# Edge layers of a graph network: inverse roots by GpSimd's power operation, and one PSUM copy moved to VectorE

### Which function is being tuned?

```python
h = jnp.maximum(_layernorm(x, axis=-1), 0.0)
x = x + _L0_gnn_ref(h, edge_index, edge_attr_32, ...)  # gated messages, segment_sum over dst, update, layer norm
h = jnp.maximum(_layernorm(x, axis=-1), 0.0)
x = x + _L1_gnn_ref(h, ..., edge_attr_96, src, dst)    # messages from h[src] and h[dst], segment_sum, update
h = jnp.maximum(_layernorm(x, axis=-1), 0.0)
x = x + _L2_gnn_ref(h, edge_index, ...)                # mean over the neighbours
h = jnp.maximum(_layernorm(x, axis=-1), 0.0)
x = x + _L3_gnn_ref(h, src, dst, ...)                  # three graph convolutions

def _layernorm(x, axis=-1, eps=1e-05):
    m = jnp.mean(x, axis=axis, keepdims=True)
    v = jnp.var(x, axis=axis, keepdims=True)
    return (x - m) / jnp.sqrt(v + eps)
```

### What was edited?

In both edge layers the inverse roots are computed by GpSimd: a new stage `powers` there, four groups behind its gathers, forms the variance and the negated mean, raises the variance to the power -0.5, and multiplies. These are four operations in `e0` and five in `e1`, where one more multiplies by a mask. VectorE's stage `roots_of` leaves both layers; the other stages keep `roots`. In `e0` VectorE copies the turned own rows out of PSUM (`own_rows`), the first stage of its list, and ScalarE's `evac_d` is gone. Waits are added on VectorE so that statistics and `yx` aren't overwritten early, and a helper's bound for stages that run past the last group is rewritten.

```diff
+POWER = 4
+POWER_LAG = 4
@@ gpsimd
+            nc.gpsimd.memset(power[:], -0.5)
...
-                pipelined(pool, EG, [(edge_gather, 0)])
+                def powers(g):
+                    w = (3 if ph is e0 else 2) * G
+                    b, before = g.at(3), (POWER if ph is e0 else POWER + 1) * g.j
+                    stats = mv[:, b, :, :, :].rearrange("p q c f -> p (q c) f")[:, 0:w, :]
+                    r = rstd[:, b, :, :].rearrange("p q c -> p (q c)")[:, 0:w]
+                    states = [(ph["norm"], g.j - 2), (ph["mx"], g.j + 1)]
+                    if ph is e0:
+                        states += [(ph["norm_y"], g.j - 6), (ph["my"], g.j - 3)]
+                    for count, value in states:
+                        need(pool, count, value if g.turn is not None else min(value, EG))
+                        pool.sem_inc(pool_turn, 1)
+                    need(pool, ph["root"], before)
+                    pool.sem_inc(pool_turn, 1)
+                    nc.gpsimd.tensor_scalar(pool_var[:, 0:w], stats[:, :, 2], 1.0 / D, EPS, ALU.mult, ALU.add)\
+                        .then_inc(ph["root"].sem, 1)
+                    nc.gpsimd.tensor_scalar(less[:, 0:w], stats[:, :, 1], -1.0, None, ALU.mult).then_inc(ph["root"].sem, 1)
+                    need(pool, ph["root"], before + 2)
+                    nc.gpsimd.tensor_tensor(r, pool_var[:, 0:w], power[:, 0:w], ALU.pow).then_inc(ph["root"].sem, 1)
+                    need(pool, ph["root"], before + 3)
+                    if ph is e1:
+                        nc.gpsimd.tensor_tensor(rstd[:, b, 1, :], rstd[:, b, 1, :], is_last[:, bass.ds(g.j * G, G)], ALU.mult)\
+                            .then_inc(ph["root"].sem, 1)
+                        need(pool, ph["root"], before + 4)
+                    nc.gpsimd.tensor_tensor(nmr[:, b, :, :].rearrange("p q c -> p (q c)")[:, 0:w], less[:, 0:w], r, ALU.mult)\
+                        .then_inc(ph["root"].sem, 1)
+
+                pipelined(pool, EG, [(edge_gather, 0), (powers, POWER_LAG, EG + (4 if ph is e0 else 0))])
@@ scalar
-                def evac_d(g):
-                    need(act, ph["tr"], g.j + 1)
-                    need(act, ph["z"], g.j - 5)
-                    nc.scalar.activation(hdT[0:D, g.at(6), :], bank[1][0:D, :], ACT.Copy).then_inc(ph["evac"].sem, 1)
...
-                    pipelined(act, EG, [(evac_d, 1), (update_act, 3), (hidden, 1), (edge_y, 4), (half_gate, 1),
+                    pipelined(act, EG, [(update_act, 3), (hidden, 1), (edge_y, 4), (half_gate, 1),
                                         (norms, 0), (evac_s, 0)])
@@ vector
+                    need(dve, ph["root"], (POWER if first else POWER + 1) * (g.j - 2))
+                    dve.sem_inc(dve_turn, 1)
                     pair_stats(xs[:, g.at(6), :, :], mv[:, g.at(3), 0, :, :])
...
+                def own_rows(g):
+                    need(dve, ph["tr"], g.j + 1)
+                    need(dve, ph["z"], g.j - 5)
+                    dve.sem_inc(dve_turn, 1)
+                    nc.vector.tensor_copy(hdT[0:D, g.at(6), :], bank[1][0:D, :]).then_inc(ph["evac"].sem, 1)
...
                 def moments_y(g):
+                    need(dve, ph["root"], POWER * (g.j + 2))
+                    dve.sem_inc(dve_turn, 1)
...
-                    stages = [(new_y, 4), (edge_moments, 0), (moments_y, 4), (times_g(ph), 5), (times_gate, 2), (new_x, 5),
-                              (sums, 2), (with_b, 0), (of_round, 0, EG + 4)]
+                    stages = [(own_rows, 1), (new_y, 4), (edge_moments, 0), (moments_y, 4), (times_g(ph), 5), (times_gate, 2), (new_x, 5),
+                              (sums, 2), (with_b, 0)]
...
-                    stages = [(spread, 2), (times_drop, 3), (home_x, 2), (new_x, 5), (edge_moments, 0), (of_round, 0), (sums, 3)]
+                    stages = [(spread, 2), (times_drop, 3), (home_x, 2), (new_x, 5), (edge_moments, 0), (sums, 3)]
```

More of the change, by code:

```diff
@@ L104, in pipelined @@
     most = max(stage[1] for stage in stages)
-    last = max([n + most] + [stage[2] for stage in stages if len(stage) > 2])
+    last = max([n + most] + [stage[1] + stage[2] for stage in stages if len(stage) > 2])
     first = (most + 2 * UNROLL - 1) // UNROLL * UNROLL
@@ L110, in step @@
         for stage, lag, *always in stages:
-            if g.turn is not None or (always and g.c < always[0]) or (not always and 0 <= g.c - lag < n):
+            if g.turn is not None or 0 <= g.c - lag < (always[0] if always else n):
                 stage(g.shift(-lag))
@@ L243, in build @@
         sq = sb("sq", [P, 2, 3 * G])
+        pool_var = sb("pool_var", [P, 3 * G])
+        less = sb("less", [P, 3 * G])
+        power = sb("power", [P, 3 * G])
         res = sb("res", [P, 2, 3 * G])
@@ L859, in standard @@
                 b = g.shift(lag).at(3)
-                need(act, ph["root"], ROOT * (g.j + lag + 1))
+                need(act, ph["root"], (ROOT if ph is dn else POWER) * (g.j + lag + 1))
                 need(act, ph["yx"], g.j - 1)
@@ L906, in norms @@
                 def norms(g):
-                    need(act, ph["root"], (ROOT if first else ROOT + 1) * (g.j + 1))
+                    need(act, ph["root"], (POWER if first else POWER + 1) * (g.j + 1))
                     need(act, ph["tr_s"], g.j - 2)
@@ L1423, in times @@
                     dve.sem_inc(dve_turn, 1)
+                    if ph is not dn:
+                        need(dve, ph["xr"], g.j)
                     nc.vector.tensor_tensor(yx[:], yg[:, g.at(2), :, :], wide(rows[:, 0, :]), ALU.mult)\
@@ L1591, in home_x @@
                         .then_inc(ph["fin_h"].sem, 1)
[L1593 to L1597, removed]
                 if not first:
@@ L1604, in _ @@
                     end_pass()
-                of_round = roots_of(ph, edge_state, not first, 3 if first else 2)
                 if first:
                     sums = sums_of(ph, lambda g: msgT[:, g.at(2), :], ph["msg"], D, ph["z"])
-                    stages = [(new_y, 4), (edge_moments, 0), (moments_y, 4), (times_g(ph), 5), (times_gate, 2), (new_x, 5),
-                              (sums, 2), (with_b, 0), (of_round, 0, EG + 4)]
+                    stages = [(own_rows, 1), (new_y, 4), (edge_moments, 0), (moments_y, 4), (times_g(ph), 5), (times_gate, 2), (new_x, 5),
+                              (sums, 2), (with_b, 0)]
                 else:
                     sums = sums_of(ph, lambda g: msgT[:, g.at(2), :], ph["msg"], D, ph["z"])
-                    stages = [(spread, 2), (times_drop, 3), (home_x, 2), (new_x, 5), (edge_moments, 0), (of_round, 0), (sums, 3)]
+                    stages = [(spread, 2), (times_drop, 3), (home_x, 2), (new_x, 5), (edge_moments, 0), (sums, 3)]
                 pipelined(dve, EG, stages)
```

### Where does the old version spend its time?

The page is one execution under the profiler, slowest core; times in us unless marked ns, Lnnn a source line. Parts: engine busy times, 40 slices in busy tenths (PEclk is TensorE's granted clock), DMA queues, the critical chain, the costliest instruction groups (busy, mean ns, idle before and its releaser), DMA issues. The chain is left out here.

```text
span 6077.1 us, 114688 instructions
## 1 busy us (share of the span) xinstructions
PE 4556.9 (75%) x21763; PEld 2878.8 (47%) x21763; DVE 4309.0 (71%) x14291; ACT 3404.1 (56%) x8530; POOL 3422.6 (56%) x3543
## 2 busy tenths in 40 slices
PE   5777888888799999799999788878878884222222
PEld 2224555555444444455555566656656663222221
DVE  6887888888788888788887688878876663222222
ACT  4665666666699999566666455545545551111110
POOL 0005666666654443444443666466657776777777
PEclk9998999999999999899999788778879885555555
DMA  0002333333333443455555577656657773222222
GB/s 18 0 0 76 105 102 105 102 103 101 101 95 93 94 94 85 111 146 145 144 146 138 157 190 194 171 157 160 163 147 182 185 183 84 61 65 66 66 65 57
DMA packets 1144861, 677.31 MB, mean 111 GB/s; under 512 B 898422, under 2 KB 1096834, under 8 KB 1144745
## 3 DMA queue, kind: packets, MB, share of 16 engines
q1 hardware_dynamic: 1031784, 527.07, 31.8%
q0 software_dynamic: 112960, 148.99, 11.6%
HBM read 445.59 MB, written 232.61 MB: 112 GB/s over the span
## 5 line engine op out<-in xcount | busy, mean ns | idle before, releaser
L724 POOL DMA_INDIRECT xs<-t,idx x1176 | 1126.6, 958 | 912.1 <-DMA idx<-at 532.0
L1197 PE MATMUL bank<-ident,msg 128*96 128x128 f32 (+1 forms) x1568 | 304.9, 328 | 862.1 <-ACT msg L995 778.2
L724 POOL DMA_INDIRECT xs<-c,idx x784 | 761.6, 971 | 294.3 <-issue 233.2
L995 ACT ACTIVATE msg<-xs,now 128x96 f32<-128x96 f32 x784 | 229.2, 364 | 1069.0 <-DMA xs<-c,idx 718.6
L1044 PE MATMUL bank<-cols,before 128*128 128x384 f32 x1756 | 730.7, 518 | 17.3 <-DVE wu_out L1336 14.1
L1197 PEld LDWEIGHTS bank<-ident,msg 128*96 128x96 f32 (+1 forms) x1568 | 217.1, 162 | 1024.7 <-ACT msg L995 663.0
L1208 PE MATMUL bank<-w,aggT 96*128 96x96 f32 (+1 forms) x3136 | 551.4, 335 | 107.7 <-DVE aggT L1497 107.4
L1672 DVE SCALAR_TENSOR_TENSOR y<-bank,now,rows 128x96 f32<-128x96 f32 x392 | 97.2, 310 | 716.3 <-PE bank L1208 716.3
L724 POOL DMA_INDIRECT xd<-in_x_dram,idx x392 | 374.5, 955 | 397.9 <-DVE xn L1567 233.1
L1208 PEld LDWEIGHTS bank<-w,aggT 96*128 96x128 f32 (+1 forms) x3136 | 518.5, 250 | 132.4 <-issue 88.6
L724 POOL DMA_INDIRECT got<-info_d,idx x392 | 388.9, 992 | 242.1 <-DMA found<-got 136.5
(11 more groups left out here) (235 smaller groups left out, 11021.6 us busy)
## 6 DMA issues: line engine op xcount, KB each, us to landing
t<-xn SPq DMA_DIRECT2D x294, 192.0 KB, 2.3
xd<-t SPq DMA_DIRECT2D x294, 192.0 KB, 3.5
goes<-goes_d SPq DMA_DIRECT2D x392, 128.0 KB
xd<-in_x_dram SPq DMA_DIRECT2D x196, 192.0 KB
t<-xo SPq DMA_DIRECT2D x196, 192.0 KB
hd<-t SPq DMA_DIRECT2D x196, 192.0 KB
hs<-t SPq DMA_DIRECT2D x196, 192.0 KB
c<-xn SPq DMA_DIRECT2D x196, 192.0 KB
```

The lines of the kernel that those rows point to most:

```text
L724: nc.gpsimd.indirect_dma_start(out=into, out_offset=None, in_=table, in_offset=bass.IndirectOffsetOnAxis(ap=indices, axis=0)).then_inc(don ...
L1197: ins = nc.tensor.transpose(bank[g.at(2)][0:m, c * P:(c + 1) * P], msg[:, g.at(2), c, 0:m], ident[:])
```

### What were the times without the change?

| | us |
|---|---|
| median of 3 runs | 6074.17 |
| lowest and highest | 6067.67, 6082.43 |
| span of the profiled execution | 6077.1 |
| PE busy in the span | 4556.9 (75%) |
| DVE busy | 4309.0 (71%) |
| POOL busy | 3422.6 (56%) |
| ACT busy | 3404.1 (56%) |

### What was predicted before the run?

TensorE was to bound the first edge layer, a GpSimd loop through gathers, home rows and powers the second. The sum, -54 + 59 us plus some unevenness of the gathers, gave about +12 us: 6086 us, range 6015 to 6175.

### Faster or slower?

Run time went up by 17.7%.

| | before | after |
|---|---|---|
| median, us | 6071.72 | 7149.09 |
| lowest and highest, us | 6067.67, 6082.43 | 7148.33, 7154.37 |
| ratio to before, 95% interval | | 1.1774 [1.176, 1.1788] |
| first edge layer, us a group | 8.02 | 14.18 |
| second edge layer, us a group | 8.78 | 13.36 |

The kernel became 1077 us slower; 6086 us with 6015 to 6175 had been forecast. The last two lines are the distance between the first and the last start of one ScalarE instruction that runs once a group, divided by 97. The differences make 97 x 6.16 = 598 us and 97 x 4.58 = 444 us, 1042 us together: the two layers hold nearly the whole loss.

The account below looks back on a forecast made before the run.

Parts of the forecast that it names:

- ScalarE loses 0.59 us, TensorE then bounds, 7.5 us a group, 54 us gained: First edge layer: ScalarE falls from 7.72 to 7.13 us a group, TensorE's 7.30 bounds; 98 x 0.55 = 54 us gained.
- VectorE gains such a copy and loses eleven root operations, 2.2 us: First edge layer: VectorE takes over the copy and sheds eleven roots of 0.17 us, with gaps some 2.2 us.
- I estimate 2.0 us for its powers: First edge layer: GpSimd's powers take 2.0 us beside about 5.0 us for four gathers, so they just fit.
- The powers of group r come after the gathers of group r+4, and those wait for the home rows of group r-2: 9.3 us a group: Second edge layer: a loop of 18.5 us for two groups; with later index loads 9.35 us a group, 59 us lost.
- The strongest way to the other side: Powers take only 1.2 us, second layer's loop shrinks to 8.9 us a group, first keeps its gain: 6030 us.
- the largest of the three chances, 0.47: Whole kernel: chance given to slower, against 0.36 for faster and 0.17 for same.

### Why was the prediction wrong?

The main cause is a circle of waits through one group, which the copy's place on VectorE closes in the first edge layer. The copy needs the transposed rows of the group before, which need that group's roots; standing first in VectorE's list, it holds back the moments from which the next roots are made. With the copy alone moved, and the roots still on VectorE, the first layer took 14.26 us a group instead of 8.02, and the kernel 6693.85 us. In the changed kernel, moving the copy behind the moments brought that layer from 14.18 to 9.41 us.

The second edge layer has no such copy, and its loss of 444 us has a cause of its own: on GpSimd the powers stand behind gathers that wait for the home rows and for the index load. With the powers one group earlier in GpSimd's list that layer fell from 13.36 to 10.22 us a group, and the kernel from 7149.09 to 6843.44 us.

- **ScalarE loses 0.59 us, TensorE then bounds, 7.5 us a group, 54 us gained.** This is the step that failed most: measured was a loss of 598 us. ScalarE was the busiest engine, at 96%, and it did lose the copy. But I only added and subtracted busy time. For the copy I priced its length (0.59 forecast, 0.69 measured) and not what it waits for, although the wait for the transposes stood in the diff. On ScalarE that wait had been 0.26 us a group, as ScalarE itself makes the rows that are transposed; on VectorE it became 8.5 us. One turn of the circle in the trace is 14.29 us: 6.4 us of ScalarE and TensorE, 3.1 us of VectorE and 4.75 us of GpSimd.
- **VectorE gains such a copy and loses eleven root operations, 2.2 us.** Right as a sum of work, and of no use: VectorE was idle 8.5 us in a group before the copy.
- **I estimate 2.0 us for its powers.** Measured, from the start of the first operation to the end of the last: 4.75 us in the first layer and 3.0 to 3.4 us in the second. The power operation alone takes 2.31 us on 128x12 and 1.67 on 128x8, where a product takes 0.21. In the first layer of the changed kernel it took 3.58 us in 70 of its 102 executions, beside VectorE's scan; in most of the others the operation before it was the longer one (2.11 us in place of 0.25). With a product in its place, the changed kernel took 6870.78 us: by its length it is worth some 280 us, the smaller part.
- **The powers of group r come after the gathers of group r+4, and those wait for the home rows of group r-2: 9.3 us a group.** Here one of two waits was seen: 13.36 us measured, 4.0 us above the forecast of 9.35. Between 3150 and 4350 us the gathers waited 182 us for the home rows, the wait that the forecast is built on, and 261 us for the index load, which the forecast priced at 0.05 us a group: 9.9 us in a group looked at, every third group, with the powers behind them. By the trace, the load itself stands in SyncE's queue behind a load that waits for VectorE's scan. This wait was there before the change too (303 us in 750 us) but no powers stood behind it then. A product in place of the power operation took back 0.7 us a group (12.65 us), the powers one group earlier in GpSimd's list 3.1 us (10.22 us).
- **The strongest way to the other side** (powers of 1.2 us, 6030 us) turned on the length of the powers, which is the smaller part. Even with a product in place of the power operation, the copy behind the moments and the powers one group earlier, the kernel took 6134.84 us, 1.1% above the kernel before. The gain forecast for the first layer didn't come there either: 7.98 us a group, not 7.5. What holds it at that value was not tested.

That slower had been given the largest of the three chances, 0.47, is luck and no credit: the loss was looked for in the second layer alone, and the first, where the greater part of it lay, was forecast to gain.

In size: all three repairs together bring back 1014 us. Alone in the changed kernel they brought 469 us (the place of the copy), 306 us (the order of GpSimd's list) and 278 us (a product for the power). That their sum, 1053 us, is close to 1014 shows that they overlap little here. The copy alone cost 621 us and the powers alone 667 us, more together than both at once: in the first layer the one alone takes 14.26 us a group, the other 9.99, and both 14.18, so that only the longer counts.

### What carries over to other kernels?

Before you move an operation to another engine's in-order list, write down what it waits for and what stands behind it there; if what stands behind it leads to what it waits for one group later, the list has become a loop, and its length is the sum of all its links, however idle the engines are. Look for the place where the wait has been met already: here behind the moments, and three groups behind the gathers instead of four. Measure an operation of unknown cost first, beside the engine's usual neighbours.

### What did the runs show of the hardware?

- GpSimd's power operation on float32 took 1.67 us for 128x8 and 2.31 us for 128x12, a product 0.20 and 0.21 us.
- A GpSimd operation that begins while VectorE runs an operation with two inputs in SBUF takes longer; one that is already under way mostly does not. Of the changed kernel's gathers 363 began inside such an operation and took 0.18 us more than the usual 0.94 (median); in 635 others it began later, and they took no more (median). A power over 128x12 began beside `xo` and was held through the scan behind it (3.58 us, 2.31 without, 1.27 apart); a product in its place took 1.49 us instead of 0.21. A power over 128x8 with the whole scan inside it took 1.67 us, as it does alone, and so did all 15 of the changed kernel that such a scan overlapped:

```profile
2023.24 0.55 DVE L1617 TENSOR_TENSOR xo<-yx,xn 128x384 f32<-128x384 f32 x1
2023.51 3.58 POOL L800 TENSOR_TENSOR rstd<-pool_var,power 128x12 f32<-128x12 f32 x1
2023.71 1.28 DVE L1526 TENSOR_TENSOR_SCAN aggT<-goes,aggT,msgT 96x512 f32<-96x512 f16 x1
...
3658.25 1.67 POOL L800 TENSOR_TENSOR rstd<-pool_var,power 128x8 f32<-128x8 f32 x1
3658.62 1.26 DVE L1526 TENSOR_TENSOR_SCAN aggT<-goes,aggT,msgT 96x512 f32<-96x512 f16 x1
```

- A gather took 0.94 us with VectorE idle, 1.82 us when it began beside the scan (with all three repairs in the kernel), and 1.24 us when it began in the last 0.3 us of a product of two tiles in SBUF. Beside the second layer's other scan, one of whose inputs lies in PSUM, it took 0.94 us.
- The Trainium skill, "GPSIMD Engine Reference", section 8 "Key points", states that GpSimd shares its SBUF interfaces with VectorE, with contention where VectorE's instruction has two SBUF inputs. The traces agree for the operations that began beside such an instruction (the 1.27 us); the powers of 1.67 us show that not each one that overlaps it pays.
- With more idle time between its products TensorE's granted clock fell: from 1.00 of 2.4 GHz in both layers, TensorE busy 91 and 96% of the stretch, to 0.79 and 0.81, busy 68 and 76%. A pair of 512-column products took 1.91 us in some groups and 1.02 in others, so the engine went between the levels of 1.2 and 2.4 GHz. With all three repairs the rows show 1.00 and 0.99 again. The lower level is a small part of the circle, by my estimate at most 0.7 of its 14.3 us: VectorE's copy began 1.40 us after the start of the transposes that it waits for, ScalarE's 0.68 us after it in the kernel before.
